# In-place row gathers, a reordered first-layer ring and deeper last-stage buffers in a transformer block with routed experts

### What does this kernel compute?

```python
h = layernorm(x) * (1 + ca) + sa
x = x + ga * attention(h)                       # linear attention, 16 heads
h = layernorm(x) * (1 + cb) + sb
# experts: 8, the best 2 of each token, hidden width 1024
scores = sigmoid(h @ gate_w.T); sel = top2(scores + expert_bias)
for e in range(8):
    out_e = (silu(rin @ w1[e].T) * (rin @ w3[e].T)) @ w2[e].T     # rin: the expert's rows
shared = silu(h @ sw1.T) * (h @ sw3.T) @ sw2.T
x = x + gb * (scatter_add(out_e) + shared)
```

### Which lines change?

The gathers write straight to `xgT(j)` instead of four staging buffers, so none waits for a turn. The ring's slots are put in another order, and its first seven loads are issued ahead of the routing's slot scatter. Blocks 0 to 11 are turned between the shared units as before; blocks 12 to 22 are turned inside the first pass of the routed layer, in other PSUM banks. In the last stage `xs` has 8 buffers instead of 4, `ya` and `yb` 4 instead of 3; VectorE takes `dve_out` four steps behind `dve_pre` instead of slice by slice; SyncE issues all four reloads of a slice before its four stores; `pe_shared2` comes one step earlier; the ring of second-layer weights has 24 units instead of 27, and six of the seven stored hidden pieces come back at once.

```diff
-RING = [188416, 192512, 159744] + [16384 + 4096 * i for i in range(8)] + [
-    163840 + 4096 * i for i in range(6)] + [49152 + 4096 * i for i in range(4)] + [
+RING = [188416, 192512] + [49152 + 4096 * i for i in range(4)] + [
+    159744 + 4096 * i for i in range(7)] + [16384 + 4096 * i for i in range(8)] + [
     4096 * i for i in range(4)]
-NU = 27
+NU = 24
...
+EARLY = 32 - FIRST_GATHER
...
+    for j in range(EARLY, NB):
+        items.append((j - EARLY, 2, 0, 0, j))
     return sorted(items)
...
 def gathers_at(k):
-    if k == 31:
-        return range(31 - FIRST_GATHER, NB)
     return range(k - FIRST_GATHER, k - FIRST_GATHER + 1) if k >= FIRST_GATHER else range(0)
+def turn_bank(j, half):
+    return (3 if j < EARLY else 6) + half
...
-    block = k + 3
+    block = k + 2
     return 84 + block // 2 + 1 if block < NB else 96
...
-            for p in range(5):
+            for p in range(6):
                 s.dma_start(hTr[p], hrd[p]).then_inc(hr_ld, 16)
...
                 for n in range(4):
-                    t = 4 * sl + n
-                    if t >= 3:
-                        s.wait_ge(out_st[t % 3], 16 * (t // 3))
-                    s.dma_start(ya[t % 3], rows2(yd[sl], 256 * n)).then_inc(ab_ld[t % 3], 16)
-                    s.dma_start(yb[t % 3], rows2(yd[sl], TOWN + 256 * n)).then_inc(ab_ld[t % 3], 16)
-                    if n:
-                        put_out(s, t - 1)
-                put_out(s, 4 * sl + 3)
+                    if sl:
+                        s.wait_ge(out_st[n], 16 * sl)
+                    s.dma_start(ya[n], rows2(yd[sl], 256 * n)).then_inc(ab_ld[n], 16)
+                    s.dma_start(yb[n], rows2(yd[sl], TOWN + 256 * n)).then_inc(ab_ld[n], 16)
+                for n in range(4):
+                    put_out(s, 4 * sl + n)
...
         def gather(g, bounds, j):
-            if j >= 4:
-                g.wait_ge(g_tr, 2 * (j - 3))
-            g.indirect_dma_start(xg[j % 4], None, h2d,
+            g.indirect_dma_start(xgT(j), None, h2d,
                                  bass.IndirectOffsetOnAxis(ap=tabs[:, j, 0:1], axis=0),
-                                 bounds_check=bounds[1], oob_is_err=False).then_inc(g_ld[j % 4], 16)
+                                 bounds_check=bounds[1], oob_is_err=False).then_inc(g_ld[j // 4], 16)
...
             elif n == 2:
+                g.wait_ge(y1_v, 32)
+                g.wait_ge(h2_p, 32)
+            elif n == 6:
                 g.wait_ge(s1_mm, s1_done(1))
-            elif n == 3:
+            elif n == 7:
+                g.wait_ge(s1_mm, s1_done(5))
+            elif n == 9:
+                g.wait_ge(s1_mm, s1_done(6))
+            elif n == 11:
                 g.wait_ge(s1_mm, 32)
-            elif n == 17:
-                g.wait_ge(g_tr, 2 * NB)
...
         def pool_experts(g):
             bounds = [g.to_reg(3071), g.to_reg(TOWN - 1), g.to_reg(2 * TOWN - 1)]
+            for n in range(7):
+                load_first(g, n)
+            load_shared(g, 5)
             g.wait_ge(slot0_st, 16)
             g.wait_ge(rt_v, RT_IX)
             for i in range(16):
...
-            load_first(g, 0)
-            load_first(g, 1)
-            load_shared(g, 5)
-            load_first(g, 2)
-            g.wait_ge(y1_v, 32)
+            load_shared(g, 6)
             g.wait_ge(h2_st, 128)
             g.wait_ge(tabs_ld, 16)
-            for j in range(4):
+            for j in range(EARLY):
                 gather(g, bounds, j)
-            load_shared(g, 6)
             load_shared(g, 7)
-            for j in range(4, 13):
+            for j in range(EARLY, NB):
                 gather(g, bounds, j)
-            for j in range(13, NB):
-                gather(g, bounds, j)
-                if j < 21:
-                    load_first(g, j - 10)
-            for n in range(128):
-                if n > 10:
-                    load_first(g, n)
+            for n in range(7, 128):
+                load_first(g, n)
...
         def pe_gathered(t, j):
-            t.wait_ge(g_ld[j % 4], 16 * (j // 4 + 1))
+            if j % 4 == 0:
+                t.wait_ge(g_ld[j // 4], 16 * len(range(j, min(j + 4, NB))))
...
-                if m % 12 in (3, 5, 7, 9):
-                    pe_shared2(t, 4 * (m // 12) + (m % 12 - 3) // 2)
+                if m % 12 in (2, 4, 6, 8):
+                    pe_shared2(t, 4 * (m // 12) + (m % 12 - 2) // 2)
...
-            for sl in range(8):
-                for n in range(4):
-                    dve_pre(v, 4 * sl + n)
-                for n in range(4):
-                    dve_out(v, 4 * sl + n)
+            for k in range(32):
+                dve_pre(v, k)
+                if k >= 4:
+                    dve_out(v, k - 4)
+            for k in range(28, 32):
+                dve_out(v, k)
```

More of the change, by code:

```diff
@@ L183, in row_ops @@
     return sum((5, 2, 2, 5)[:g])
-RING = [188416, 192512, 159744] + [16384 + 4096 * i for i in range(8)] + [
-    163840 + 4096 * i for i in range(6)] + [49152 + 4096 * i for i in range(4)] + [
+RING = [188416, 192512] + [49152 + 4096 * i for i in range(4)] + [
+    159744 + 4096 * i for i in range(7)] + [16384 + 4096 * i for i in range(8)] + [
     4096 * i for i in range(4)]
 NR = len(RING)
-NU = 27
[L191 to L194, removed]
+NU = 24
+UNIT = [73728 + 4096 * i for i in range(21)] + [184320, 16384, 20480]
+HT = [159744 + 5888 * i for i in range(4)] + [53248, 59136, 65536, None]
+SMALL = [71424, 49152, 51200] + [24576 + 2048 * i for i in range(12)] + [
+    188416 + 2048 * i for i in range(4)]
 LEAD = 6
 FIRST_GATHER = 20
+EARLY = 32 - FIRST_GATHER
 S1_UNITS = [(0, 0), (1, 0), (2, 0), (0, 1), (1, 1), (2, 1)] + [(hc, h) for hc in range(3, 8) for h in range(2)]
@@ L388, in _build @@
         s1_h = sem("s1_h")
-        g_ld = [sem("g_ld%d" % i) for i in range(4)]
+        g_ld = [sem("g_ld%d" % i) for i in range(6)]
         g_tr = sem("g_tr")
@@ L404, in _build @@
         hs_ld = sem("hs_ld")
-        u_ld = e1_ld + [sem("u_ld25"), sem("u_ld26")]
-        u_first = [len(range(i, 128, NR)) for i in range(NR)] + [0, 0]
+        u_ld = e1_ld[0:NU]
+        u_first = [len(range(i, 128, NR)) for i in range(NU)]
         e2_mm = sem("e2_mm")
@@ L410, in _build @@
         gb_ld = [sem("gb_ld0"), sem("gb_ld1")]
-        x1s_ld = [sem("x1s_ld%d" % i) for i in range(4)]
-        ab_ld = [sem("ab_ld%d" % i) for i in range(3)]
+        x1s_ld = x_ld
+        x1s_first = 1
+        ab_ld = [sem("ab_ld%d" % i) for i in range(4)]
         sh_mm = sem("sh_mm")
@@ L415, in _build @@
         out_v = sem("out_v")
-        out_st = [sem("out_st%d" % i) for i in range(3)]
+        out_st = [sem("out_st%d" % i) for i in range(4)]
         blk = st.enter_context(nc.Block())
@@ L486, in _build @@
         s1g = [sm(0, 2048, F32), sm(2048, 2048, F32)]
-        xg = [big(49152 + 4096 * i, 4096, BF16) for i in range(4)]
         ring = [big(o, 4096, BF16) for o in RING]
@@ L492, in _build @@
         hTr = [big(o, 5888, BF16) if o is not None else sm(3584, 5888, BF16) for o in HT]
-        yst = [big(o, 2048, F32) for o in LOW[0:3]] + [sm(0, 2048, F32)]
-        gbs = [big(64256, 1024, F32), sm(2048, 1024, F32)]
+        yst = [big(o, 2048, F32) for o in SMALL[0:3]] + [sm(0, 2048, F32)]
+        gbs = [big(183296, 1024, F32), sm(2048, 1024, F32)]
         pair = lambda a: a.rearrange("p (a c) -> p a c", a=2)
-        xs = [pair(big(o, 2048, F32)) for o in LOW[3:7]]
-        ya = [pair(big(o, 2048, F32)) for o in LOW[7:9] + HIGH[0:1]]
-        yb = [pair(big(o, 2048, F32)) for o in HIGH[1:4]]
+        xs = [pair(big(o, 2048, F32)) for o in SMALL[3:11]]
+        ya = [pair(big(o, 2048, F32)) for o in SMALL[11:15]]
+        yb = [pair(big(o, 2048, F32)) for o in SMALL[15:19]]
         gated = pair(sm(10944, 2048, F32))
@@ L616, in sync_experts @@
             s.wait_ge(e1_mm, 84)
-            for p in range(5):
+            for p in range(6):
                 s.dma_start(hTr[p], hrd[p]).then_inc(hr_ld, 16)
-            s.wait_ge(e1_mm, 86)
-            for p in (5, 6):
-                s.dma_start(hTr[p], hrd[p]).then_inc(h6_ld, 16)
+            s.wait_ge(e1_mm, 85)
+            s.dma_start(hTr[6], hrd[6]).then_inc(h6_ld, 16)
             s.wait_ge(e1_mm, 96)
@@ L625, in sync_experts @@
             load_gate(s, 0)
-            for n in range(4):
-                load_x1(s, n)
+            for t in range(8):
+                load_x1(s, t)
+            s.wait_ge(e1_c, 96)
+            load_gate(s, 1)
             for sl in range(8):
-                if sl == 0:
-                    s.wait_ge(e1_c, 96)
-                    load_gate(s, 1)
                 for i in range(4):
@@ L634, in sync_experts @@
                 for n in range(4):
-                    t = 4 * sl + n
-                    if t >= 3:
-                        s.wait_ge(out_st[t % 3], 16 * (t // 3))
-                    s.dma_start(ya[t % 3], rows2(yd[sl], 256 * n)).then_inc(ab_ld[t % 3], 16)
```

(67 more changed lines are left out.)

### What did one profiled run look like?

The page is one execution under the profiler, slowest core; times in us unless marked ns, Lnnn a source line. Parts: engine busy times, 40 slices in busy tenths (PEclk is TensorE's granted clock), DMA queues, the critical chain, the costliest instruction groups (busy, mean ns, idle before and its releaser), DMA issues.

```text
span 1868.0 us, 31219 instructions; the slowest of 8 cores (1852.2 to 1868.0 us)
## 1 busy us (share of the span) xinstructions
PE 1368.6 (73%) x9985; PEld 844.7 (45%) x9985; DVE 549.3 (29%) x1044; ACT 422.6 (23%) x746; POOL 454.0 (24%) x545
## 2 busy tenths in 40 slices
PE   0626888969766967879937999999995746737374
PEld 0523333424332433334525777767774535526253
DVE  0712465104555546431211111111111012232144
ACT  0511334203333223220211222222121110101111
POOL 1000000000000225514230111111012563636443
PEclk9857888988887988989957999999997877868687
DMA  9899967799904434365599999999999998989965
GB/s 188 202 166 174 173 129 136 127 178 184 138 13 114 112 124 170 95 131 120 142 201 161 179 178 177 175 168 175 177 209 199 186 213 201 203 187 204 216 183 164
DMA packets 103472, 306.83 MB, mean 164 GB/s; under 512 B 22969, under 2 KB 57233, under 8 KB 93986
## 3 DMA queue, kind: packets, MB, share of 16 engines
q0 software_dynamic: 48928, 218.37, 65.5%
q1 hardware_dynamic: 54402, 86.48, 16.3%
HBM read 446.93 MB, written 54.68 MB: 269 GB/s over the span
## 4 chain that ended last, share of the span: by engine, by line
PE 43%; DMA 32%; issue 10%; DVE 8%; ACT 3%; POOL 2%; SPq 2%; DVEq 0%; POOLq 0%; ACTq 0%
PE pb L1111 12%; PE pb L958 9%; DMA BIG<-w13p 7%; DMA BIG<-yd 6%; PE pb L1068 6%; PE pb L1005 5%; DMA BIG<-wmod 4%; DMA BIG<-h2d,SM 3%; PE pb L1151 2%; DMA BIG<-w2p 2%; DVE SM L1512 2%; DMA ebc<-ebias 2%; DMA out<-BIG 2%; DMA BIG<-wkt 2%; PE pb L896 2%
## 5 line engine op out<-in xcount | busy, mean ns | idle before, releaser
L1111 PE MATMUL pb<-BIG 128*128 x2944 | 388.2, 272 | 12.0 <-DMA BIG<-w13p 9.8
L1111 PEld LDWEIGHTS pb<-BIG 128*128 128x128 bf16 x2944 | 283.4, 96 | 104.5 <-issue 24.3
L958 PE MATMUL pb<-BIG 128*128 128x512 bf16 x1024 | 264.7, 415 | 16.5 <-DMA BIG<-wkt 10.7
L1151 PE MATMUL pb<-BIG 128*128 x1288 | 182.9, 292 | 58.3 <-ACT BIG L1424 18.8
L825 POOL DMA_INDIRECT yd<-BIG,SM x144 | 148.1, 1028 | 190.2 <-ACT BIG L1424 149.0
L1151 PEld LDWEIGHTS pb<-BIG 128*128 128x128 bf16 x1288 | 133.6, 104 | 95.6 <-issue 67.6
L958 PEld LDWEIGHTS pb<-BIG 128*128 128x128 bf16 x1024 | 102.2, 105 | 155.2 <-issue 69.2
L1649 DVE SCALAR_TENSOR_TENSOR SM<-pb,SM 128x128 bf16<-128x128 f32 x184 | 56.4, 346 | 355.5 <-ACT SM L1388 311.3
L1172 PE MATMUL pb<-BIG 128*128 128x256 bf16 x512 | 69.6, 295 | 109.1 <-DVE SM L1666 109.0
L809 POOL DMA_DIRECT2D BIG<-w13p x128 | 68.7, 542 | 318.2 <-PE pb L1111 284.5
L1005 PE MATMUL pb<-BIG 128*128 128x512 bf16 x512 | 133.1, 413 | 11.5 <-ACT BIG L1276 11.5
(11 more groups left out here) (162 smaller groups left out, 1440.3 us busy)
## 6 DMA issues: line engine op xcount, KB each, us to landing
BIG<-w13p POOLq DMA_DIRECT2D x128, 512.0 KB, 33.3
BIG<-wmod POOLq DMA_DIRECT2D x24, 2048.0 KB, 20.4
BIG<-w2p POOLq DMA_DIRECT2D x64, 512.0 KB, 11.9
BIG<-yd SPq DMA_DIRECT2D x64, 256.0 KB
BIG<-xin SPq DMA_DIRECT2D x8, 1024.0 KB, 33.4
BIG<-wqt POOLq DMA_DIRECT2D x4, 2048.0 KB, 30.3
BIG<-wot POOLq DMA_DIRECT2D x4, 2048.0 KB, 17.7
BIG<-xown SPq DMA_DIRECT2D x8, 1024.0 KB, 6.2
```

The lines of the kernel that those rows point to most:

```text
L958: ins = t.matmul(P[p % 2], lhs, rhs, start=(ic == 0), stop=(not is_v and ic == NIC - 1))
L1111: ins = t.matmul(P[q % 6][:, 256 * h:256 * h + 256], xgT(j)[:, ic * 128:(ic + 1) * 128], BIG[:, RING[r]:RING[r] + 4096][:, bass.ds(expert_ ...
L1151: ins = t.matmul(P[m % 4][:, 256 * h:256 * h + 256], hTr[hc][:, j * 128:(j + 1) * 128], BIG[:, UNIT[u]:UNIT[u] + 4096][:, bass.ds(expert_a ...
```

### How long did it take before?

| | |
|---|---|
| time, median of 3 (lowest to highest) | 1882.46 us (1873.3 to 1902.35) |
| the profiled execution: its time, its span | 1869.92 us, 1868.0 us (slowest core; the others from 1852.2) |
| TensorE / VectorE / ScalarE / GpSimd busy | 73% / 29% / 23% / 24% |
| DMA queue of GpSimd / of SyncE, share of 16 engines' span | 65.5% / 16.3% |
| the chain that ended last | TensorE 43%, DMA 32%, issue 10%, VectorE 8% |
| first routed layer (L1111) | 388.2 us busy |
| routed second layer (L1151), idle before it | 182.9 us busy, 58.3 us idle |
| shared second layer (L1172), idle before it | 69.6 us busy, 109.1 us idle, of it 109.0 us released by VectorE |

### What happened to the run time?

The kernel now needs 3.2% less time.

With the change the kernel takes 1832.27 us in the median (1815.21 to 1865.27, 4 runs) against 1880.57 us of the kernel before on the same chip: ratio 0.968, 95% interval 0.961 to 0.974, faster by 3.2%. Run once more on another chip the ratio is 0.970 (0.960 to 0.980). The profiled execution took 1820.48 us, its slowest core 1818.6 us.

A forecast was written before the change was run, and what follows sets the result against it. The prediction took the DMA stream to bound the kernel from the routing to the end. Its terms, 18 + 21 = 39 us, took 1882 to 1843 us, range 1812 to 1876.

The forecast's parts named there:

- The bound: From the routing to the end, the DMA stream bounds the kernel; engines full at 175 GB/s in the first expert layer.
- TensorE waiting in that layer anyway: First expert layer: eleven turns move in where TensorE waits anyway, though it was 99.6 us busy of 100.
- One price: First expert layer: one 512 KB piece of w13p costs about 3.0 us at 175 GB/s, TensorE just keeping level.
- The first term: Ahead of the first routed layer: 21 us of loads moved into idle DMA, less 3 us, gives 18 us.
- seven early ring loads: Ahead of the first layer: seven loads at 3.0 us each fill idle DMA, 21 us of the stream.
- a slot scatter that now comes later: Behind the sixth shared load, it moves the first gather from 872.30 to about 896 us; charged 3 us.
- the free gathers: Ahead of the first layer: all gathers queue at once instead of four buffers waiting for turns; no separate gain given.
- The way in which it was to end slower: Later scatter and last shared load delay the first layer by 24 us, last stage DMA-bound: about 1906 us; slower chance 0.06.
- one cause: Last stage: the next slice's gating no longer waits for the previous slice's output, so TensorE's stalls shrink.
- The size, 21 us: Last stage: of roughly 50 us idle DMA from 1550 us on, 21 us counted as recovered.
- the tail: End of the last stage: its chain of scatter, reload and store stays; the final 68 us had DMA at 0.55.

### Why was the prediction right in the sum and not in every step?

Forecast was 1843 us, a gain of 39 us, with 18 us from the stretch ahead of the first routed layer and 21 us from the last stage. Measured were 1832 us in the median, a gain of 48 us (60 us by the ratio of 0.968), with 22 to 25 and 26 to 32 us.

**The main cause is idle time of the DMA engines that the change fills, at two places.** In the 220 us behind the last normalized row (about 800 us into the kernel) it falls from 62.4 us to between 29 and 34, and the stretch from that row to the end of the first layer, the first part, gets 22 to 25 us shorter; in the last stage, from there to the end, it falls from 59.9 to 30 us, and the stage gets 26 to 32 us shorter. Undoing parts moves the idle time and the stretch together: with each gather waiting again for a turn of an earlier block, the first place has 87.4 us idle and the first layer ends 45 us later than changed; with the last-stage orders of VectorE and SyncE both put back, the second has 54.3 us idle and the stage is 25.7 us longer.

**The bound was read rightly for the first layer.** The forecast said that the stream of loads bounds the kernel from the routing to the end. In the first layer it does: with all turns put ahead of the first routed matmul, that matmul came 21 us later and the end of the layer only 4 us. The forecast also had TensorE waiting in that layer anyway, although before the change it was busy for 99.57 of 100 us there. It waits only as changed (busy 47.09 of 50 us), since the layer begins 37 to 41 us earlier and the loads come no faster.

One price was too low: the forecast took 3.0 us for a piece of 512 KB, from 175 GB/s, and TensorE as level with the loads. But the 175 GB/s hold the stores of the layer's results too. GpSimd's queue, which carries the loads, moved 158.8 GB/s from 1100 to 1200 us before and 159.5 GB/s from 1060 to 1325 us after, so a piece took 3.3 us and the 16 pieces of a pass 53 us, where TensorE's pass took 50 us. The loads were the slower of the two already before, and the 52 to 53 us of a pass as changed are theirs. The pieces are bf16 in SBUF and float32 in HBM, twice the bytes, so about 319 GB/s are read, an estimate. The Trainium skill, page "HBM Reference", section "Specifications (TRN2)", gives about 358 GB/s per core when both cores of a pair stream; by that estimate the loads of this trace stay 11% below it, with 319, and the measured rate decides here.

**The first term came out a little low, and its split was wrong.** The forecast gave the gain to seven early ring loads (21 us of stream) less 3 us for a slot scatter that now comes later, and passed over the free gathers without a figure. The 21 us were too much by its own working, because three ring loads already went out ahead of the first gather (872.30 us) in the kernel before:

```profile
861.09 1.17 POOL L809 DMA_DIRECT2D BIG<-w13p  x2
...
864.49 0.54 POOL L809 DMA_DIRECT2D BIG<-w13p  x1
```

So four loads are new there, 12 us at the forecast's 3.0 us for each and 13 us at 3.3. Putting the seven loads back behind the scatter cost 9.8 us, the net of later loads and earlier gathers. The term left at nothing is the larger one: making each gather wait for a turn again cost 45 us. The new order has the ring loads 7 and up behind the last gather, so a waiting gather holds back the gathers and the loads as well, and in that state the first part ends 23 us later than before the change. So the new order of the queue is good only with gathers that don't wait. What free gathers are worth in the old order, where eight ring loads went out between the last ten gathers, no run shows. That 18 us came near the measured 22 to 25 is in part luck: a term counted too high stood in for one left out.

The slot scatter did delay the gathers, by 15 us (first gather 64 us after the last normalized row before, 79 after) where 24 were forecast. What that delay costs by itself, charged at 3 us, was not told apart.

**The way in which it was to end slower** was the later slot scatter and the last shared load behind twelve gathers, costing 24 us and more. As changed, it did not come about: the first routed matmul comes 37 to 41 us earlier, and from 900 to 950 us the engines are full at 228 GB/s. With waiting gathers, however, the first part was 23 us longer than before.

With waiting gathers and all turns ahead of the first layer, 18 ring loads go out within 9.65 us as soon as the last gather is issued; the wait stood on GpSimd's queue and held them back. The Trainium skill, page "DMA: Bandwidth & Descriptors", section "Anatomy of one DMA — SWDGE (gpsimd) path", says that the DMA engines don't wait on semaphores and that any wait sits on the issuing sequencer. This trace agrees, with these 18 loads.

**In the last stage the forecast named one cause where there are two, and the smaller one.** It said that the next slice's gating would no longer wait for the previous slice's output, that TensorE's stalls would shrink, and that 21 us would come of that. TensorE's wait for VectorE did shrink, from 108 us in the median of the cores to 67 us, and 80 on the second chip. But with VectorE's old order put back alone, the stage grew by 3.5 us only (on the slowest core, where this wait went from 41 to 90 us, from 429 to 446 us). What carries more is SyncE's queue, which the forecast did not mention: with three reload buffers and the stores between the reloads put back alone, its wait for VectorE rose from 77 to 210 us in the median and the stage grew by 14.6 us.

Both put back cost 25.7 us, to the 453.1 us of before, and TensorE's wait came back to 115 us. That each order alone keeps part of the supply going is read from these stage times, one profile each; the kernel's time, 0.979 of before in both cases, does not tell SyncE's order alone from both.

The size, 21 us, was low by 5 to 11 us: of some 50 us of idle DMA it took less than half as recoverable, and 30 of 59.9 us were. That the tail stays was right: as changed, 1750 to 1800 us still has a DMA share of 0.60.

What stays open: the depth of four buffers and the issue of all reloads ahead of the stores were undone together and not told apart.

### What carries over to other kernels?

Where the DMA engines are the bound, look for the windows with a low DMA share ahead of the full stretch, and for the wait that stands at the head of the issuing queue there: all that is queued behind it waits as well. The length of a wait does not tell its worth: six cores of the changed kernel on which TensorE waited 78 to 92 us for VectorE took 424 to 437 us for the last stage, and two with 41 and 51 us took 429 and 428. Undo a cause alone before crediting it, and then read all the cores, not the slowest alone. And price a new order with its neighbour: the same order of ring loads goes with a gain when the gathers are free and cost 23 us when they waited.

### What did the runs show that was not expected?

Two orders can cover for each other: put back alone, VectorE's and SyncE's cost 3.5 and 14.6 us of the last stage, together 25.7. The first layer grew longer, from 408.6 us to 423.7 and 426.7, as it began earlier: TensorE's clock was granted at 0.97 to 1.00 from 1000 to 1350 us, and it was the loads that were late: 52 to 53 us from one pass to the next, the time of 16 loads at 3.3 us, instead of the 50 us that TensorE took before. The thin stretch ahead of the first layer also went with a lower clock of TensorE: before, it was granted at 0.50 (1.2 GHz of 2.4) from 960 to 1000 us, where TensorE was busy for about 8 of 20 us, after 4.78 of 20 from 940 to 960; after the change it was 1.00 from 940 to 1150 us, with TensorE busy for 18 to 20 of 20 us from 940 to 1000.
